# Query and key stacks turned by DMA, and an f16 second product in the ternary MLP

## The edit

Stage B: the stacks have two buffers each, SyncE starts two transposing DMAs for each batch, and the transposes, both copies and their semaphore are gone; the turned stacks lie in another order. Stage D: the second product takes f16 high and low halves of the Gelu's output against f16 ternary weights, with the bias in two f16 halves. ScalarE computes each Gelu twice, into f32 and into f16, and VectorE subtracts for the low half. The ternary weights are made in the routed part of stage B, behind `weights(1)` and ahead of the first expert tile. The loops of stage D are unrolled, it reads x straight from `x_all`, and the stores are started by SyncE.

```diff
@@ -556,10 +556,10 @@
     x_in = c.sb("b_x_in", [P, 2, TT, D])
     xTh = c.sb("b_xTh", [P, N], F16)
     xTl = c.sb("b_xTl", [P, N], F16)
-    qs = c.sb("b_qs", [P, TT, G * HH, CH], F16)
-    ks = c.sb("b_ks", [P, TT, G * HH, CH], F16)
-    qsT = c.sb("b_qsT", [P, 2, G, N], F16)
-    ksT = c.sb("b_ksT", [P, 2, G, N], F16)
+    qs = c.sb("b_qs", [P, 2, TT, G * HH, CH], F16)
+    ks = c.sb("b_ks", [P, 2, TT, G * HH, CH], F16)
+    qsT = c.sb("b_qsT", [P, 2, TT, G, P], F16)
+    ksT = c.sb("b_ksT", [P, 2, TT, G, P], F16)
     qmT = c.sb("b_qmT", [P, 2, N], F16)
     v = c.sb("b_v", [P, 2, TT, G * HH, 32])
     v_next = c.sb("b_v_next", [P, TT, D])
...
+            def turn_stacks(b, p):
+
+                sp.wait_ge(lo_ready, 2 * b + 2)
+                if b > 1:
+                    sp.wait_ge(st_ready, (b - 1) * G * HH)
+                for src, dst, ready in ((qs, qsT, qsT_ready), (ks, ksT, ksT_ready)):
+                    sp.dma_start_transpose(dst[:, p, :, :, :].rearrange("p t g q -> p (t g) q"),
+                                           src[:, p, :, :, :].rearrange("p t h c -> p (t h c)")).then_inc(ready, 16)
+
             load(2, 0)
             load(3, 1)
-            with sp.Fori(1, B // 2 - 1) as i:
-                for p in range(2):
-                    b = 2 * i + p
+            sp.wait_ge(slots_set, 14)
+            turn_stacks(0, 0)
+            for b in range(B - 1):
+                if 2 <= b < B - 2:
                     sp.wait_ge(x_turned, b + 1)
-                    load(b + 2, p)
+                    load(b + 2, b % 2)
+                turn_stacks(b + 1, (b + 1) % 2)
...
@@ -737,19 +746,6 @@
                 nc.tensor.matmul(a, xTh[:, s], w["B_wl"][:, :], start=False, stop=False)
                 nc.tensor.matmul(a, xTl[:, s], w["B_wh"][:, :], start=False, stop=True).then_inc(qkv_made, 1)
 
-            def turn_stack(b, slot, stack):
-
-                if stack is qs:
-                    pe.wait_ge(lo_ready, 2 * b + 2)
-                else:
-                    pe.wait_ge(qsT_ready, b + 1)
-                for g in range(G):
-                    for t in range(TT):
-                        last = nc.tensor.transpose(side_h[:, g * N + t * P:g * N + (t + 1) * P],
...
@@ -766,8 +762,8 @@
 
                 n = b * G + g
                 if g == 0:
-                    pe.wait_ge(qsT_ready, b + 1)
-                    pe.wait_ge(ksT_ready, b + 1)
+                    pe.wait_ge(qsT_ready, 16 * (b + 1))
+                    pe.wait_ge(ksT_ready, 16 * (b + 1))
                 if not (isinstance(n, int) and n == 0):
                     pe.wait_ge(max_ready, n)
                 for hh in range(HH):
...
@@ -832,17 +828,15 @@
                         scores(b + 1, 1 - p, 0)
                     if g == 0 and next1:
                         qkv(b + 1, 1)
-                    if g == 1 and next1:
-                        turn_stack(b + 1, 1 - p, qs)
                     if g == 2 and not first:
                         if next1:
-                            pe.wait_ge(ksT_ready, b + 2)
+                            pe.wait_ge(lo_ready, 2 * b + 4)
                         turn_back(b - 1, 0)
                     if g == 3 and next2:
                         if not first:
                             pe.wait_ge(back_read, 2 * b)
                         else:
-                            pe.wait_ge(ksT_ready, b + 2)
+                            pe.wait_ge(lo_ready, 2 * b + 4)
                         turn_x(b + 2, p)
                     scores_t(n, p, g, (0, 1))
                     before = (b, p, g - 1) if g > 0 else (b - 1, 1 - p, G - 1)
...
@@ -862,11 +854,10 @@
             qkv(0, 0)
             qkv(0, 1)
             pe.wait_ge(slots_set, 14)
-            turn_stack(0, 0, qs)
-            turn_stack(0, 0, ks)
-            scores(0, 0, 0)
+            pe.wait_ge(lo_ready, 2)
             turn_x(1, 1)
             qkv(1, 0)
+            scores(0, 0, 0)
             each_batch(pe, batch)
             attend_s0(B - 1, 1, G - 1)
...
+                if t == 0 and not (isinstance(b, int) and b < 2):
+                    act.wait_ge(qsT_ready, 16 * (b - 1))
+                    act.wait_ge(ksT_ready, 16 * (b - 1))
                 src = ps_side[:, 0:SC].rearrange("p (j h f) -> p j h f", j=3, f=F)
                 pair = [P, G * HH, 2, F]
-                nc.scalar.mul(qs[:, t, :, 0:2 * F].rearrange("p h (j f) -> p h j f", f=F),
...
-
-            def q_rows(b, p):
-                act.wait_ge(stacks_turned, 2 * b + 1)
-                nc.scalar.copy(qsT[:, p, :, :].rearrange("p g n -> p (g n)"), side_h).then_inc(qsT_ready, 1)
 
             def exps(n, g):
                 if not (isinstance(n, int) and n < 2):
...
@@ -956,18 +943,14 @@
                 dve.wait_ge(xTh_ready, b + 1)
...
-            def k_rows(b, p):
-                dve.wait_ge(stacks_turned, 2 * b + 2)
-                nc.vector.tensor_copy(ksT[:, p, :, :].rearrange("p g n -> p (g n)"), side_h).then_inc(ksT_ready, 1)
 
...
@@ -1432,6 +1421,10 @@
                     if q + 2 < QS * s + QS:
                         turn_y(q + 2)
                 count(s)
+            pe.wait_ge(total_ready, 1)
+            pe.wait_ge(consts_set, B2_ZERO)
+            nc.tensor.matmul(ps_row[:, COL:COL + 2], ones[:, :], total[:, :], start=True, stop=True)\
+              .then_inc(sum_ready, 1)
             blocks = w["hl"][:, :, :, :].rearrange("p n l d -> p (n l d)")
             r = {}
             for u in range(UNITS + 2):
@@ -1628,6 +1621,29 @@
                 else:
                     fin_normalise(nc, dve, fin, x_all, g, 1, 0, Q)
 
+            def ternary():
+
+                dve.wait_ge(sum_ready, 1)
+                nc.vector.tensor_scalar(scale[:, :], ps_row[:, COL:COL + 2], 1.0 / (4 * D * D), 1e-8, ALU.mult, ALU.max)
+                dve.drain()
+                nc.vector.reciprocal(rscale[:, :], scale[:, :])
+                dve.drain()
+                for j in range(2):
+                    src = w[f"D_W{j + 1}"][:, :]
+                    nc.vector.tensor_scalar(tern[:, :], src, rscale[:, j:j + 1], None, ALU.mult)
+                    dve.drain()
+                    nc.vector.tensor_scalar(tern[:, :], tern[:, :], MAGIC, None, ALU.add)
+                    dve.drain()
+                    nc.vector.tensor_scalar(tern[:, :], tern[:, :], -MAGIC, None, ALU.add)
+                    dve.drain()
+                    nc.vector.tensor_scalar(tern[:, :], tern[:, :], -1.0, 1.0, ALU.max, ALU.min)
+                    dve.drain()
+                    nc.vector.tensor_tensor(tern[:, :], tern[:, :], src, ALU.subtract)
+                    dve.drain()
+                    nc.vector.tensor_tensor(w[f"D_t{j + 1}"][:, :], src, tern[:, :], ALU.add).then_inc(w["D_made"], 1)
+                    dve.drain()
+
+            dve.wait_ge(w["D_ready"], W_D)
             for q in range(QS):
                 y_low(q)
             dve.wait_ge(consts_set, CONSTS_SET)
@@ -1636,12 +1652,17 @@
             table(0)
             weights(0)
             b2_low()
+            for j in range(2):
+                last = nc.vector.tensor_reduce(total[:, j:j + 1], w[f"D_W{j + 1}"][:, :], AX_X, ALU.add,
+                                               apply_absolute_value=True)
+            last.then_inc(total_ready, 1)
             for q in range(QS, 2 * QS):
                 y_low(q)
             choose(1)
             place(1)
             table(1)
             weights(1)
+            ternary()
             lower(0)
             lower(1)
             done = 0
@@ -2172,40 +2193,32 @@
     TM = BANK // P
     TURNS = TILES // TM
     C = 4
-    MAGIC = 1.5 * 2.0 ** 23
-
-    x_in = c.sb("d_x_in", [P, 2, TM, D])
...
-            def outputs(i, p):
-                if not (isinstance(i, int) and i < 2):
+            def outputs(i):
+                p = i % 2
+                if i == 0:
+                    pe.wait_ge(bias_step, 3)
+                if i >= 2:
                     pe.wait_ge(out_used, i - 1)
-                pe.wait_ge(h_ready, i * C + C)
+                pe.wait_ge(low_dve, (i + 1) * C)
                 for t in range(TM):
+                    s = slice(t * P, (t + 1) * P)
                     for j in range(C):
-                        nc.tensor.matmul(ps_out[p][:, t, :], h[:, p, j, t * P:(t + 1) * P], wt2[:, j * P:(j + 1) * P],
-                                         start=(j == 0), stop=False)
-                    last = nc.tensor.matmul(ps_out[p][:, t, :], ones_row[:, :], w["D_b2"][:, :],
-                                            start=False, stop=True)
+                        cols = wt2[:, j * P:(j + 1) * P]
+                        nc.tensor.matmul(ps_out[p][:, t, :], hh[:, p, j, s], cols, start=(j == 0), stop=False)
+                        nc.tensor.matmul(ps_out[p][:, t, :], hl[:, p, j, s], cols, start=False, stop=False)
+                    nc.tensor.matmul(ps_out[p][:, t, :], ones_h[:, :], b2h[:, :], start=False, stop=False)
```

(112 more changed lines are left out.)

144 lines of the change are left out of this document (45 added, 99 removed).

## The computation

```python
q = jnp.einsum('btd,hdf->bhtf', x, Wq)      # k, v alike
wei = jnp.einsum('bhtf,bhsf->bhts', q, k) * d ** (-0.5)
wei = jax.nn.softmax(jnp.where(mask, wei, -jnp.inf), axis=-1)
attn = jnp.einsum('bhts,bhsf->bhtf', wei, v)
...
def _ternary(w):
    scale = jnp.maximum(jnp.mean(jnp.abs(w)), 1e-08)
    w_t = jnp.clip(jnp.round(w / scale), -1.0, 1.0)
    return w + jax.lax.stop_gradient(w_t - w)
h = jnp.einsum('bsd,fd->bsf', x, _ternary(W1)) + b1
h = jax.nn.gelu(h, approximate=False)
out = jnp.einsum('bsf,df->bsd', h, _ternary(W2)) + b2
```

## The kernel as it stood

| | |
|---|---|
| median of 3 runs (lowest, highest) | 1536.38 us (1535.01, 1537.82) |
| the profiled execution, its own time | 1535.41 us |
| its span | 1533.8 us |
| mean granted TensorE clock, share of full | 0.917 |
| busy over the span: PE, DVE, ACT, POOL | 82%, 70%, 55%, 54% |
| stretch 330 to 720 us (attention of B and routing): PE, DVE, ACT busy | 285.61, 232.13, 186.40 us |
| granted clock in that stretch | 0.84 |
| stretch 1455 to 1534 us (stage D): PE, DVE, ACT busy | 67.33, 36.07, 24.49 us |
| granted clock in that stretch | 0.91 |
| VectorE idle ahead of the first expert tile, at 735.14 us | 31.46 us |
| the last tile of stage C normalised by VectorE, start | 1448.68 us |
| the first step of the ternary weights on VectorE, start | 1451.63 us |

### One profiled run, no edit

One profiled execution on the slowest core, in us unless ns is written; L12 is line 12 of the kernel. 1 busy time (PEld: TensorE's weight loads), 2 busy tenths in 40 slices (PEclk: granted clock), 3 DMA queues, 4 the chain that ended last, 5 costly groups with the idle time before them and its releaser, 6 DMA issues. The chain is left out here.

```text
span 1533.8 us, 37744 instructions
## 1 busy us (share of the span) xinstructions
PE 1253.1 (82%) x13051; PEld 881.4 (57%) x13051; DVE 1072.5 (70%) x2788; ACT 846.7 (55%) x1794; POOL 826.2 (54%) x1000
## 2 busy tenths in 40 slices
PE   6999999967888888750899876788888899898597
PEld 4777777753444444350566554556666667666465
DVE  4888888854666666652344775988898988887444
ACT  6777777724655565530222226766666777776132
POOL 1334444343444444457852632897887877777312
PEclk9999999986999999855899998999998999999699
DMA  6344444233000000001322320121223112312211
GB/s 193 63 90 89 89 89 89 55 60 141 8 7 7 7 7 3 1 3 51 90 76 74 91 56 15 36 46 33 46 38 71 32 33 41 54 31 45 54 49 35
DMA packets 188814, 80.44 MB, mean 52 GB/s; under 512 B 159507, under 2 KB 180756, under 8 KB 188694
## 3 DMA queue, kind: packets, MB, share of 16 engines
q1 hardware_dynamic: 180662, 56.94, 17.7%
q0 software_dynamic: 6464, 16.79, 3.9%
q10 hardware_dynamic: 1568, 5.11, 0.9%
HBM read 18.38 MB, written 16.52 MB: 23 GB/s over the span
## 5 line engine op out<-in xcount | busy, mean ns | idle before, releaser
L1802 POOL TENSOR_SCALAR_AFFINE_SELECT c_sc<-c_sc 128x1024 f16<-128x1024 f16 x128 | 159.1, 1243 | 94.2 <-DVE c_sc L2074 93.3
L217 POOL TENSOR_TENSOR a_onhl<-a_on,a_onhl 128x384 f16<-128x384 f32 (+1 forms) x96 | 90.2, 944 | 207.1 <-ACT a_onhl L392 207.0
L2074 DVE SCALAR_TENSOR_TENSOR c_sc<-c_ps_sc,c_sc 128x384 f16<-128x384 f32 x256 | 130.1, 549 | 44.4 <-ACT c_sc L2008 43.8
L915 ACT ACTIVATE b_probs<-b_ps_st 128x384 f32<-128x384 f32 x256 | 112.1, 492 | 57.4 <-PE b_ps_st L800 53.8
L1479 ACT ACTIVATE m_hh<-m_ps_h 128x512 f16<-128x512 f32 x78 | 46.6, 597 | 166.2 <-PE m_ps_h L1390 164.7
L1912 PE MATMUL c_ps_sc<-c_qT,c_kT 64*128 64x256 f32 x512 | 96.2, 448 | 49.5 <-DVE c_sc L2074 48.9
L2008 ACT ACTIVATE c_sc<-c_ps_sc 128x384 f16<-128x384 f32 x256 | 112.4, 497 | 36.1 <-PE c_ps_sc L1914 35.9
L975 DVE TENSOR_REDUCE b_negmax<-b_ps_sc 128x4 f16<-128x512 f32 (+1 forms) x128 | 116.7, 956 | 12.5 <-PE b_ps_sc L779 12.5
L1607 DVE SCALAR_TENSOR_TENSOR m_hl<-m_ps_h,m_hh 128x512 f16<-128x512 f32 x78 | 53.8, 689 | 100.8 <-ACT m_hh L1479 100.8
L1785 POOL TENSOR_TENSOR c_oghl<-c_og,c_oghl 128x256 f16<-128x256 f32 x128 | 109.2, 853 | 1.0 <-ACT c_oghl L2016 1.0
L1929 PE MATMUL c_ps_att<-c_vh,c_sc 128*128 128x65 f16 x1536 | 95.1, 197 | 17.9 <-POOL c_sc L1802 17.9
(11 more groups left out here) (316 smaller groups left out, 4439.4 us busy)
## 6 DMA issues: line engine op xcount, KB each, us to landing
moe_rows<-b_zeros ACTq DMA_DIRECT2D x2, 2496.0 KB, 11.8
moe_out<-fin_tiles SPq DMA_DIRECT2D x78, 64.0 KB
a_piece<-in_L_ffn_W_dram POOLq DMA_DIRECT2D x8, 512.0 KB, 5.9
a_x_in<-in_L_attn_x_dram SPq DMA_DIRECT2D x16, 128.0 KB, 5.4
out_dram<-d_final POOLq DMA_DIRECT2D x8, 256.0 KB, 2.7
b_x_in<-x_all SPq DMA_DIRECT2D x14, 128.0 KB, 2.0
c_x_in<-x_all SPq DMA_DIRECT2D x14, 128.0 KB, 2.8
a_piece<-in_L_attn_w_qkv_dram POOLq DMA_DIRECT2D x3, 512.0 KB, 5.6
```

Of the source, the lines that this page charges most:

```text
L217: nc.gpsimd.tensor_tensor(onhl[:, p, t, 1, m0 * P:m1 * P], on[:, n % 2, 0:(m1 - m0) * P], onhl[:, p, t, 0, m0 * P:m1 * P], ALU.subtract).t ...
L915: nc.scalar.activation(probs[:, g % 2, hh, :], ps_st[hh % 2][:, 0:SC], ACT.Exp, scale=EXP_SCALE)\
L1802: nc.gpsimd.affine_select(out=diag, in_=diag, compare_op=ALU.is_ge, fill=0.0, base=0, pattern=[[0, 4], [0, 2], [1, P]], channel_multiplier ...
L2074: nc.vector.scalar_tensor_tensor(sc[:, (h // 2) % 2, 1, h % 2, :], ps_sc[h % 2][:, 0:SC], SCALE, sc[:, (h // 2) % 2, 0, h % 2, :], ALU.mul ...
```

## Measured

New time over old: 0.9858, so faster.

| | before | after |
|---|---|---|
| median us (lowest, highest; runs) | 1535.7 (1531.32, 1537.82; 4) | 1513.19 (1510.48, 1516.65; 4) |
| ratio, 95% interval | | 0.9858 [0.9824, 0.9892] |
| span of the profiled execution, us | 1533.8 | 1508.7 |
| mean granted clock | 0.917 | 0.903 |

A forecast was written before the change was run, and what follows sets the result against it. Stage B was held bound by its ring of waits, stage D's turns by TensorE, then VectorE. 1536.4 - 33 + 5 - 9 + 1 gave about 1500 us; likeliest 1502 us, range 1488 to 1522 us.

The forecast's parts named there:

- the ring: Stage B: no engine is full; maxima turned, queries lowered, transposed scores and four exponentials set the pace from group to group.
- 33 us from 15 batches: Stage B, group 1: without turning the stacks, 2.2 us less in each of 15 batches, 33 us.
- the 3.7 us expected for the group afterwards: Stage B, group 1: without the turning it takes about 3.7 us, where 5.92 us was read before.
- 5 us given back in the first batch: Stage B, first batch: its stacks wait for the DMA in the open, which gives back some 5 us.
- Two DMAs a batch fit beside the work: Stage B: later DMAs have about 12 us; one with twice the data lands in 4.3 us, so two should fit.
- the strongest way to slower: Stage B: DMAs land later than 12 us, each batch waits 3 us or more, near 1550 us; slower 0.09.
- Stage D, 9 us: Stage D: f16 second product and ternary weights made earlier give 9 us in all.
- 3 us over the turns: Stage D: a turn goes from 8.08 to about 7.7 us, VectorE becoming the limit; 3 us less over the turns.
- 4 us from the earlier start of the first product: Stage D's start: the first product no longer waits for the ternary weights, ready at 1457.96 us; about 4 us.
- 3 us from a shorter last product: Stage D's end: the last product is shorter by 3 us.
- the 1 us of the routing: Routing: 1 us lost, as the weights' 7 us fall into VectorE's 31 us of idle time before the experts.
- the attention's term: Stage B: 33 us saved in 15 batches, some 5 us given back in the first.

The follow-up runs named there:

- MLP part alone: Kernel before with only the hunks outside `stage_b_attention` (ternary weights made ahead of the experts, f16 second product with high and low halves): 1527.69 us, ratio 0.9939.

## Afterwards

### Why the prediction came out as it did

**The main cause.** The kernel became faster mainly because turning the stacks by DMA takes a chain of waits out of group 1 of the attention (a batch of 256 rows has four groups of heads, 0 to 3; the stacks were turned in group 1). Where TensorE had its full granted clock, group 1 fell from 4.93 to 3.14 us in each batch. Put back step by step as dead work, that is with results that nobody reads and with the DMAs still doing the real turning, TensorE's 16 transposes brought it to 3.85 us, ScalarE's copy waiting for them to 4.50 us, and VectorE's copy behind those to 4.93 us. With the attention part of the change alone the kernel took 1516.86 us beside 1536.84 us of before, 20 us less; batches 1 to 13 took 221.15 us in place of 240.12. With the full chain put back into the changed kernel they took 242.19 us, and the whole 1532.46 us beside 1533.98 us. That kernel still holds the change of stage D, which by itself brought the time to 0.9939 of before; at 0.9991 it is 8 us slower than that. The trace of the attention shows 2 of the 8 us, and the rest is open. The smaller part of the gain is stage D.

**The direction and the ring: right.** The prediction held that no engine is full, and that the pace is set by the ring of waits from the lowering of the queries over scores and exponentials to the next lowering. The runs bear that out: two copies of the same size, put in as work that waits for nobody, left group 1 at 3.15 us. They were tried without the transposes beside them. The Trainium skill, "TensorE: Matmul & The Clock Gate", section "Architectural detail: the array is 16× 32×32, not 1× 128×128", says that ScalarE and VectorE take their instructions strictly in order. By that, a copy that waits ahead of the exponentials holds them up, and the trace agrees: with the transposes and ScalarE's waiting copy put back the exponentials began 2.10 us into the group, with the transposes alone 1.46 us.

**33 us from 15 batches, 2.2 us each in group 1: mis-sized, by two steps.** The attention's batches gave 15.5 us.

First, the 2.2 us a batch were read from a batch whose group 1 took 5.92 us. A stretch of some 3.4 us at a granted clock of 0.50 (a low stretch) had fallen into it, as into group 1 of 4 of the 13 batches from 1 to 13; the value in the others is 4.93 us. At full clock the step is worth 1.79 us. The miss would have been larger, but the 3.7 us expected for the group afterwards were too long as well (3.14 us measured), which by luck took back 0.56 of the 0.99 us.

Second, the prediction left groups 2 and 3 as they were. Group 2 went from 5.13 to 5.37 us at full clock. Before, when VectorE had copied the key stack, TensorE had already made the scores that its row maxima need, so the maxima began with no idle time:

```profile
479.31 0.69 DVE L970 COPY b_ksT<-b_ps_side 128x1024 f16<-128x1024 f16 x1 [2.25 <-PE b_ps_side L748]
...
480.15 1.83 DVE L975 TENSOR_REDUCE b_negmax<-b_ps_sc 128x4 f16<-128x512 f32 x2
```

Now it waits for them, 0.37 us in the changed kernel:

```profile
488.96 0.29 DVE L966 TENSOR_TENSOR b_qmT<-b_ps_st,b_qsT 128x256 f16<-128x256 f16 x1 [0.61 <-PE b_ps_st L784]
489.62 1.83 DVE L958 TENSOR_REDUCE b_negmax<-b_ps_sc 128x4 f16<-128x512 f32 x2 [0.37 <-PE b_ps_sc L775]
```

With VectorE's copy put back, group 2 was back at 5.13 us. Group 3 went from 4.88 to 5.02 us, where ScalarE starts the f16 high half of the next queries 0.14 us later behind TensorE's product. Ahead of it ScalarE idled 0.59 us before and 0.73 us in the kernel with the full chain put back:

```profile
469.05 0.38 ACT L897 ACTIVATE b_qs<-b_ps_side 128x256 f16<-128x256 f32 x1 [0.59 <-PE b_ps_side L738]
```

```profile
469.33 0.38 ACT L914 ACTIVATE b_qs<-b_ps_side 128x256 f16<-128x256 f32 x1 [0.73 <-PE b_ps_side L753]
```

Every kernel measured with the DMAs has 5.02 us there, with or without the old chain, and both without them 4.88 us. Two more waits, for both DMAs, stand ahead of it in ScalarE's list. But batch 1, which has the same waits and stands ahead of the loop over the batches, takes 4.88 us in all of these kernels; so the waits alone are not the cause, and that it is their counts, which the loop has to work out, is only argued.

The sum at full clock: -1.79 + 0.24 + 0.14 = -1.41 us a batch, -18.3 us over batches 1 to 13, of which 17.5 were measured. The rest is in the main the clock. Low stretches went from 6 to 11 in these batches, but now lie in group 3, where one costs about 0.5 us, and before 4 of the 6 reached into group 1, where one cost 1.0 us. What the batches took above 13 times the sum of their groups at full clock, the low stretches in the main, is 240.12 - 233.2 = 6.9 us before and 222.65 - 214.9 = 7.8 us after. Outside these 13 batches the saving did not come: batch 0 took 2.2 us longer, and batches 14 and 15 together only 0.25 us less.

**5 us given back in the first batch: too much.** The DMA was in the open, and TensorE idled 1.67 us for the key stack, but the next batch's first product had been moved ahead of the scores and covered part of the time. The first lowering of the queries came 1.7 us earlier than before, counted from the end of stage A, and batch 0 then took 20.31 us for 18.09: 0.5 us net. In that lies the batch's own saving in group 1 (6.38 us before, 4.16 after), which the prediction counts among its 15 batches; without it 2.8 us stand against the 5 that were reserved. The granted clock in batch 0 was 0.80 before and 0.58 after, so how much of the 2.8 us is the DMAs' is not shown.

**Two DMAs a batch fit beside the work: right, but for the first ones.** They land in 3.2 us of the some 12 us that they have. Only batch 1's, beside the zeroing stores, took up to 7.7 us, and TensorE idled 0.8 us for it once. That each batch would wait for them, the strongest way to slower, did not come about.

**Stage D, 9 us: near in sum, 8.1 us by the trace, partly by luck.** The forecast's three parts, 3 us over the turns, 4 us from the earlier start of the first product and 3 us from a shorter last product, add up to 10 and not 9 us; if the 9 had the 1 us of the routing in it, the sum took that off twice. With the MLP part alone the kernel took 1527.69 us beside 1536.84. The turn went from 8.08 to 7.60 us (7.7 was said), with VectorE as the new limit: 3.4 us from the first turn to the last. The first output came 2.9 us sooner after stage C, where 4 were said. The last turn, a part of the 3.4, gave only 0.6 us of the 3: VectorE idled 1.43 us for the last product before and still 0.51 us now, and the rest of the turn is its own list. The end behind it, whose store SyncE now starts, is 1.8 us shorter, which was not forecast and made up for part of the miss.

**The ternary weights made in the routing: free.** The 1 us set aside for it was not needed: their chain of 8.0 us on VectorE was finished 22.27 us ahead of the experts' first low half.

In sum: from the end of stage A to the last lowering of the queries, 28 us were forecast (33 less 5) and 17.2 us came, by the trace; stage D and the routing were forecast at 8 us and gave 8.1. The predicted 1502 us lie 11 us under the measured 1513.19 us, and that is the size of the miss in the attention's term.

### What to carry to other kernels

Before a group's time is taken from one iteration, look at the same group in ten of them, with the granted clock beside it: here 5.92 us was 4 in 13, and 4.93 us the rule. When a chain of waits leaves a ring, what it had hidden comes out behind it; walk on to the next groups and ask what each engine did in the time that is now gone. A copy's price is not its duration but what it waits for and who stands behind it in the same list: 1.05 us of copy cost nothing when it waited for nobody, and a copy of the same size that waited for TensorE, with TensorE's next transposes waiting for it, cost 0.65 us.

### What the runs showed of the hardware

Between about 380 us and the end of the attention, the granted clock fell to 0.50 (1.2 GHz) for stretches of some 3.4 us and rose again to 1.00. In the changed kernel this happened in 11 of 13 batches, at the same place in group 3, some 17 us apart. With 16 dead transposes a batch put back it happened 4 times, with ScalarE's chained copy as well 5 times, with the full chain 6 times, as before, and with the two copies alone 10 times. So it follows neither the copies nor the DMAs, which were there in all five of these kernels. Whether it is TensorE's own work or the length of a batch is not shown, as the two changed together: the three kernels without the transposes take 17.0 to 17.1 us a batch and have 9 to 11 low stretches, the five with them 17.5 to 18.6 us and 4 to 6. The Trainium skill, "TensorE: Matmul & The Clock Gate", section "What's actually happening", says that the clock follows how busy TensorE has been, "the default state is throttled, and activity releases the throttle"; the run with the transposes put back agrees in direction, with more work for TensorE and 4 low stretches in place of 11. TensorE's busy share by itself (85% before, 87% after, 88% with the transposes back) does not order the 6, 11 and 4; what does is open. Nor did TensorE stand idle for long: its longest idle stretch in these batches was 0.83 us in all of these kernels.

A transposing DMA of 0.25 MB from SBUF to SBUF landed in 3.2 us, and twice the data in 4.3 us (stage A). By a straight line through these two, an estimate, 2.1 us of the 3.2 do not grow with the size. Beside 5 MB of zeroing stores one took up to 7.7 us.
